# Order of the first loads and the sum of all rows in a graph-attention and slice-mixer kernel

### Which function is being tuned?

```python
def gnn(x, adj, W_gcn, W_att, a_att):           # called with layernorm(x)
    tmp = cat([0, logmap0(x)[:, 1:] @ W_gcn])
    h_in = logmap0(proj(expmap0(tmp)))
    h = h_in @ W_att
    e = h @ a_att[:128] + (h @ a_att[128:]).T
    att = softmax(where(adj > 0, e, MASK_FILL), axis=1)
    emb = proj(elu(att @ h))
    return expmap0(sigmoid(logmap0(emb)))
x = x + gnn(layernorm(x), adj, ...)
x = x + ffn(layernorm(x), W_x, W_slice, b_x, b_slice, temperature, ...)   # slice weights, mixer
```

### What was edited?

The three weights of the attention product (a_att, W_att, W_gcn) are issued on SP ahead of x, and the other seven behind x and ahead of adj; ScalarE issues none of the ten and runs one Exp ahead of its copies. GpSimd's memsets are reordered. `turn_x` and `x_statistics` of the first four blocks stand later among the products that make `Wgc`. `sum_v` of the first step becomes `sum_g`: two products, of ghi and of glo, with eight columns, the upper and the lower part of 1/w.

```diff
-        csum = sb("csum", [4, 4 * P], F32, gs)
+        csum = sb("csum", [8, 4 * P], F32, gs)
+        iw8 = sb("iw8", [P, NT // 4, 8], F32R, gs)
...
 # SP
+                sp.dma_start(a2B[:, :], a_att[P:2 * P, :].rearrange("p a -> a p").to_broadcast([P, P]))\
+                    .then_inc(s_wg, 16)
+                sp.dma_start(WAf[:, :], W_att).then_inc(s_wg, 16)
+                sp.wait_ge(s_wz, 1)
+                sp.dma_start(Wg[1:P, 1:P], W_gcn).then_inc(s_wg, 16)
             for b in range(NSB):
                 sp.dma_start(xs[:, b, :, :]..., xp_v[b, :, :, :, :]).then_inc(s_xs[b], 16)
+                sp.wait_ge(s_wz, 4)
+                sp.dma_start(WAe[1:P, 1:P], W_att[1:P, 1:P]).then_inc(s_w, 16)
+                sp.dma_start(Wx_n[:, :, :], W_x.rearrange("(h q) d -> q h d", q=HD)).then_inc(s_w, 16)
+                sp.dma_start(Wsl[:, :], W_slice).then_inc(s_w, 16)
...
 # ACT
-                act.wait_ge(s_wz, 4)
-                act.dma_start(Wg[1:P, 1:P], W_gcn).then_inc(s_wg, 16)
...
+            act.wait_ge(s_one, 1)
+            act.activation(tm[:, 7:8], ones[:, 0:1], ACT.Exp)
...
 # PE, start-up
-            for b in range(2):
-                turn_x(b)
             pe.wait_ge(s_wg, 16 * 3)
             pe.transpose(pST[:, 0:P], Wg[:, :], identf[:, :]).then_inc(s_tr, 1)
-            turn_x(2)
+            turn_x(0)
             pe.wait_ge(s_trc, 2)
             mm(pST[:, P:P + 1], WgT[:, :], v2[:, :]).then_inc(s_tr, 1)
-            turn_x(3)
+            turn_x(1)
             pe.wait_ge(s_trc, 3)
             pe.wait_ge(s_ctr, 1)
             mm(pST[:, 2 * P:3 * P], centre[:, :], Wg[:, :]).then_inc(s_tr, 1)
+            for b in range(2, 4):
+                turn_x(b)
...
 # PE, first step
+            def sum_g(c):
+                k = 4 * c
+                for half in (ghi, glo):
+                    last = mm(pL[0:8, :], iw8[:, c, :], half[:, k:k + 4, :].rearrange("p a d -> p (a d)"),
+                              start=c == 0 and half is ghi, stop=c == PARTS - 1 and half is glo)
+                last.then_inc(s_cs, 1)
...
-            def spread_v():
+            def spread_v(rows):
                 pe.wait_ge(s_csc, 1)
-                for i in range(4):
-                    last = mm(pL[:, 0:1], csum[:, i * P:(i + 1) * P], identf[0:4, i:i + 1], start=i == 0, stop=i == 3)
+                for r in range(rows):
+                    i = r % 4
+                    last = mm(pL[:, 0:1], csum[0:rows, i * P:(i + 1) * P], identf[0:rows, r:r + 1],
+                              start=r == 0, stop=r == rows - 1)
...
                         if behind == 0 and n % GPM == 0:
-                            pe.wait_ge(s_iw, 1)
-                            sum_v(n // GPM, n64[:, 17, :])
+                            pe.wait_ge(s_i8, 2)
+                            sum_g(n // GPM)
...
 # DVE, start-up
-            x_statistics(0)
             dve.wait_ge(s_wg, 16 * 3)
...
+            x_statistics(0)
             dve.wait_ge(s_tr, 2)
...
 # DVE, first step
-                dve.reciprocal(N64(17), N64(19)).then_inc(s_iw, 1)
...
                 for c in range(2):
                     lower_g(c)
+                dve.reciprocal(N64(17), N64(19)).then_inc(s_iw, 1)
+                dve.wait_ge(s_iw, 1)
+                iwv = N64(17).rearrange("p (c i) -> p c i", i=4)
+                dve.tensor_copy(iw8[:, :, 0:4], iwv).then_inc(s_i8, 1)
+                dve.wait_ge(s_i8, 1)
+                tts(iw8[:, :, 4:8], iwv, iw8[:, :, 0:4].bitcast(F32), ALU.subtract).then_inc(s_i8, 1)
```

More of the change, by code:

```diff
@@ L350, in gnn_ffn @@
         s_csc = sem("column_sums_copied")
+        s_i8 = sem("inverted_w_split")
         s_wexp = sem("w_ready")
@@ L528, in wait_sp @@
                     sp.sem_inc(sp_tick, 1)
+            with nc.allow_non_contiguous_dma(reason="small weights"):
+                sp.dma_start(a2B[:, :], a_att[P:2 * P, :].rearrange("p a -> a p").to_broadcast([P, P]))\
[3 more added lines that the diff above has]
+                sp.dma_start(Wg[1:P, 1:P], W_gcn).then_inc(s_wg, 16)
             for b in range(NSB):
@@ L532, in _ @@
                     .then_inc(s_xs[b], 16)
+            with nc.allow_non_contiguous_dma(reason="small weights"):
+                sp.wait_ge(s_wz, 4)
+                sp.dma_start(WAe[1:P, 1:P], W_att[1:P, 1:P]).then_inc(s_w, 16)
+                sp.dma_start(Wx_n[:, :, :], W_x.rearrange("(h q) d -> q h d", q=HD)).then_inc(s_w, 16)
+                sp.dma_start(Wsl[:, :], W_slice).then_inc(s_w, 16)
+                sp.dma_start(bxT[:, :], b_x.rearrange("(h q) -> q h", q=HD)).then_inc(s_w, 16)
+                sp.dma_start(bsB[:, :], b_slice.rearrange("(a g) -> a g", a=1).to_broadcast([P, G]))\
+                    .then_inc(s_w, 16)
+                sp.dma_start(tmpB[:, :], temperature.rearrange("a h b c -> a (h b c)").to_broadcast([P, H]))\
+                    .then_inc(s_w, 16)
+                sp.dma_start(obB[:, :], out_b.rearrange("(a d) -> a d", a=1).to_broadcast([P, D]))\
+                    .then_inc(s_ob, 16)
             def load_adj(s, q):
@@ L633, in _ @@
             pool.memset(Wg[:, :], 0.0).then_inc(s_wz, 1)
[L634 to L637, removed]
             pool.memset(ones[:, :], 1.0).then_inc(s_one, 1)
-            pool.memset(first_row[:, :], 0.0).then_inc(s_fr, 1)
-            pool.wait_ge(s_fr, 1)
-            pool.memset(first_row[0:1, :], 1.0).then_inc(s_fr, 1)
             pool.memset(identf[:, :], 0.0).then_inc(s_id, 1)
@@ L647, in _ @@
                                    pattern=[[-1, P]], channel_multiplier=1).then_inc(s_id, 1)
+            pool.memset(first_row[:, :], 0.0).then_inc(s_fr, 1)
+            pool.wait_ge(s_fr, 1)
+            pool.memset(first_row[0:1, :], 1.0).then_inc(s_fr, 1)
+            pool.memset(WAe[:, :], 0.0).then_inc(s_wz, 1)
+            pool.memset(isol[:, :], 0.0).then_inc(s_wz, 1)
+            pool.wait_ge(s_wz, 3)
+            pool.memset(WAe[0:1, 0:1], 1.0).then_inc(s_wz, 1)
             pool.memset(expo[:, 0, :], 0.5).then_inc(s_one, 1)
@@ L788, in _ @@
         def _(act):
-            with nc.allow_non_contiguous_dma(reason="small weights"):
-                act.wait_ge(s_wz, 4)
-                act.dma_start(Wg[1:P, 1:P], W_gcn).then_inc(s_wg, 16)
[L792 to L804, removed]
+            act.wait_ge(s_one, 1)
+            act.activation(tm[:, 7:8], ones[:, 0:1], ACT.Exp)
             def copy_xT(b):
@@ L1260, in _ @@
                 stream(0, 0, False)
-                spread_v()
+                spread_v(8)
                 zero_slices()
@@ L1294, in _ @@
                     sum_v(c, beta)
-                spread_v()
+                spread_v(4)
                 pe.wait_ge(s_gh2, 1)
@@ L1484, in _ @@
             dve.tensor_copy(WgT[:, :], pST[:, 0:P]).then_inc(s_trc, 1)
-            x_statistics(1)
+            x_statistics(0)
             dve.wait_ge(s_tr, 2)
             dve.tensor_copy(Wg[:, 0:1], pST[:, P:P + 1]).then_inc(s_trc, 1)
-            x_statistics(2)
+            x_statistics(1)
             dve.wait_ge(s_tr, 3)
             dve.tensor_copy(Wgc[:, :], pST[:, 2 * P:3 * P]).then_inc(s_trc, 1)
+            x_statistics(2)
             x_statistics(3)
@@ L1607, in _, with sum_of_all @@
             dve.wait_ge(s_flag, 1)
-            def sum_of_all():
+            def sum_of_all(rows):
                 dve.wait_ge(s_cs, NT // 4)
-                dve.tensor_copy(csum[:, :], pL[0:4, :]).then_inc(s_csc, 1)
+                dve.tensor_copy(csum[0:rows, :], pL[0:rows, :]).then_inc(s_csc, 1)
             def isolated():
@@ L1801, in _ @@
                         slice_weight()
-                sum_of_all()
+                sum_of_all(8)
                 isolated()
@@ L1843, in _ @@
             with dve.Else():
-                sum_of_all()
+                sum_of_all(4)
                 isolated()
```

### What did one profiled run look like?

How to read it: one execution, slowest core, us unless ns; L and a number is a source line. 1 busy time by engine, 2 the same in 40 slices (tenths; PEclk the granted TensorE clock), 3 DMA queues, 4 the chain that set the end, 5 groups by cost and what they waited for, 6 DMA issues and landing times.

```text
span 981.7 us, 18530 instructions
## 1 busy us (share of the span) xinstructions
PE 918.7 (94%) x5945; PEld 703.6 (72%) x5945; DVE 705.0 (72%) x1439; ACT 696.3 (71%) x1155; POOL 206.9 (21%) x152
## 2 busy tenths in 40 slices
PE   2949999999999999999999999999999998779998
PEld 2935567777676777777777777776767676558998
DVE  2999536686969696878778787869696966637334
ACT  1627659888888888797878788888888886553330
POOL 0027001031213030313222231312131404300000
PEclk9959999999999999999999999999999999899999
DMA  9728969999999999999999999999999995076843
GB/s 263 277 113 315 347 256 400 406 362 403 387 409 380 410 382 410 381 405 389 403 388 387 405 385 403 389 404 382 410 380 408 384 334 164 11 248 212 255 125 109
DMA packets 128839, 326.03 MB, mean 332 GB/s; under 512 B 7816, under 2 KB 46088, under 8 KB 128800
## 3 DMA queue, kind: packets, MB, share of 16 engines
q1 hardware_dynamic: 101872, 300.76, 80.4%
q10 hardware_dynamic: 26928, 24.76, 7.4%
HBM read 301.39 MB, written 24.12 MB: 332 GB/s over the span
## 4 chain that ended last, share of the span: by engine, by line
PE 67%; DVE 19%; issue 6%; ACT 3%; ACTq 2%; POOL 1%; DMA 1%; DVEq 0%; POOLq 0%
PE acc L1065 38%; PE pair L1065 12%; PE tp L1138 9%; PE pST L1065 5%; DVE mask L1514 4%; DVE r L1749 3%; ACT adjT L932 2%; DVE lg L1751 2%; DVE r L1758 2%; PE tp L1428 1%; DVE vst L1473 1%; PE tp L1199 1%; DMA swl<-slice_weights_scratch 1%; DVE xst L1467 1%; ACTq L796 1%
## 5 line engine op out<-in xcount | busy, mean ns | idle before, releaser
L932 ACT ACTIVATE adjT<-tp 128x1024 fp32r<-128x1024 uint8 x512 | 493.4, 1034 | 90.8 <-PE acc L1065 61.7
L1065 PE MATMUL acc<-adjT,ghi 128*128 128x512 f32 x1024 | 434.6, 424 | 14.4 <-ACT adjT L932 10.5
L1065 PE MATMUL acc<-adjT,glo 128*128 128x512 f32 x1024 | 403.3, 394 | 0.0
L1514 DVE TENSOR_SCALAR mask<-adj 128x2048 uint8<-128x2048 int32 x256 | 338.0, 1330 | 62.2 <-PE tp L1138 60.3
L1065 PEld LDWEIGHTS acc<-adjT,ghi 128*128 128x128 f32 x1024 | 193.6, 189 | 77.0 <-ACT adjT L932 24.7
L1065 PEld LDWEIGHTS acc<-adjT,glo 128*128 128x128 f32 x1024 | 194.2, 190 | 35.2 <-issue 3.6
L1138 PEld LDWEIGHTS tp<-identb,mask 128*128 128x128 bf16 x2048 | 117.9, 99 | 75.2 <-issue 62.6
L1138 PE MATMUL tp<-identb,mask 128*128 128x128 bf16 x2048 | 160.2, 222 | 2.1 <-DVE flag L1604 2.1
L691 POOL TENSOR_TENSOR sw<-es,r 128x1024 f32<-128x1024 f32 x29 | 76.5, 2638 | 170.6 <-DVE r L1760 170.6
L663 POOL TENSOR_TENSOR c<-c,expo 128x8 f32<-128x8 f32 x16 | 26.2, 1637 | 269.4 <-ACT c L850 269.4
L1749 DVE TENSOR_REDUCE r<-pair 128x16 f32<-128x1024 f32 x29 | 35.4, 1219 | 51.1 <-PE pair L1065 51.1
(11 more groups left out here) (344 smaller groups left out, 969.5 us busy)
## 6 DMA issues: line engine op xcount, KB each, us to landing
adj<-in_adj_dram SPq DMA_DIRECT2D x128, 2048.0 KB, 11.1
slice_weights_scratch<-sw ACTq DMA_DIRECT2D x15, 1024.0 KB, 12.5
swl<-slice_weights_scratch SPq DMA_DIRECT2D x11, 1024.0 KB, 6.7
xs<-in_x_dram SPq DMA_DIRECT2D x16, 256.0 KB, 12.4
xin<-in_x_dram ACTq DMA_DIRECT2D x16, 256.0 KB, 14.7
x_scratch<-x ACTq DMA_DIRECT2D x16, 256.0 KB, 10.1
inT<-slice_weights_scratch SPq DMA_DIRECT2D x4, 1024.0 KB, 7.6
out_dram<-lg SPq DMA_DIRECT2D x16, 256.0 KB, 2.5
```

Source lines behind the costliest of these rows:

```text
L932: act.activation(adjT[:, n % NAT, :], tp8[m % NTP][:, n % GPM, :], ACT.Copy, bias=-FLOOR)\
L1065: return pe.matmul(out_ap, lhsT, rhs, start=start, stop=stop)
L1514: ts(mask[:, h % NMB, :, :], adjb[q % NBUF].rearrange("p (a h j) -> p a h j", a=TA, h=MPQ)[:, :, h % MPQ, :], 0, FLOOR, ALU.is_gt, ALU.add ...
```

### What were the times without the change?

| | before |
|---|---|
| time, median of 3 runs | 984.46 us (984.02 to 984.9) |
| profiled execution | 983.5 us, its span 981.7 us |
| busy share | PE 94%, DVE 72%, ACT 71%, POOL 21% |
| chain that ended last | PE 67%, DVE 19%, issue 6%, ACT 3%, ACTq 2% |
| mean granted TensorE clock | 0.976 |
| ACT finishes issuing its ten transfers | 20.3 us |
| flag written (DVE, L1604) | 64.58 to 64.73 us |
| first aggregation product | 71.0 us |

### What was predicted before the run?

The prediction took one serial start-up chain, ScalarE's ten weight transfers then VectorE's statistics, to bound the kernel at the start, and TensorE the first step. Its sum: 984.5 - 14 - 7 + 0.5 = 964 us, range 960 to 970.

### Faster or slower?

New time over old: 0.9817, so faster.

| | before | after |
|---|---|---|
| time, median | 984.24 us (981.64 to 984.9) | 966.12 us (963.93 to 967.5) |
| profiled execution, its span | 983.5 us, 981.7 us | 963.93 us, 962.2 us |
| first V statistics of the chain start, last end | 27.18, 46.47 us | 15.80, 36.61 us |
| flag written (start) | 64.58 us | 54.72 us |
| first aggregation product | 71.00 us | 61.10 us |

The ratio of the times is 0.9817, 95% interval 0.9801 to 0.9833: the kernel is 18 us faster, 1.8% of its time. The table places the 19.5 us by which the two profiled spans differ: 9.9 us at the flag, 11.1 us more in the first step up to the copy of the sums, another 0.8 us in the steps behind it, and then 2.3 us given back in the tail, which is what follows the sixteenth step.

What follows compares the result with a forecast made beforehand.

Steps and rivals of the forecast that it cites:

- ScalarE's issuing of the ten transfers bounds the start-up, and VectorE's statistics follow gapless: Start-up: ScalarE cannot turn to its first copy before 20.3 us; VectorE's statistics then run gapless from 27.18 to 46.47 us.
- Wgc ready at 9 to 10 us, V statistics from 11.6 us, 14 us gained: Start-up: with ScalarE freed, 27 sets of 0.77 us follow from 11.6 us, ending at 32.4 instead of 46.5 us.
- 0.45 us less, times sixteen, about 7 us: First step: sixteen sums of 0.95 us become pairs of one-pass products at about 0.5 us each, about 7 us saved.
- just keeps up: First step: VectorE, about 2.8 us per mask and lower half, does not take over as limit from TensorE's new 3.05 us.
- Below 0.5 us: First step: three small operations for the eight columns and four more spreading products cost below 0.5 us together.
- The strongest way to a slower kernel: Start-up and first step: weights and adjacency queued behind x delay slice weights and first masks; about 988 us, chance slower 0.02.

### Why was the prediction right?

The forecast of 964 us named both causes rightly. Their sizes were wrong, by 4 us too much and 4 us too little, and that the sum came out near the 966.1 us measured is luck.

**What was cut.** The kernel is 18.1 us faster (ratio 0.9817) by two separate causes. ScalarE no longer spends the first 20.3 us at issuing ten weight transfers, and the attention weights come first: the flag is written 9.9 us earlier. And each of the sixteen sums of all rows takes TensorE 0.45 us in place of 0.95 us, with shorter products behind it: 57.7 us from the first aggregation product to the copy of the sums become 46.6 us. Each part run alone shows its own share: with the loads alone changed the kernel took 972.8 us, with the flag 10 us earlier and the first step nearly as before (57.3 us); with the sums alone changed it took 975.8 us, with the flag as late as before (65.5 us) and a first step of 47.3 us.

**ScalarE's issuing of the ten transfers bounds the start-up, and VectorE's statistics follow gapless: right.** The statistics on VectorE still run gapless, 0.77 us for four rows, to the end of the stage; they only begin 11.4 us earlier (27.18 to 15.80 us, with two more sets behind that point). With the three attention weights alone back on ScalarE, beside x, the flag came at 58.9 us, between the 64.6 us before and the 54.7 us after.

**"Wgc ready at 9 to 10 us, V statistics from 11.6 us, 14 us gained": the step that failed.** The folded weight Wgc was ready at 12.1 us, VectorE's statistics of V began at 15.8 us, and the flag gained 9.9 us. The forecast gave the three weights ahead of x only their time of issue, about 3 us; issuing took 1.3 us, and the transfer itself was what cost. W_gcn has 127 rows, and from 3.5 to 4.5 us the trace shows 12 GB/s with the transfer engines 0.05 busy. At that rate its 63 KB would take 5.4 us, an estimate from these two numbers. The transfer held up the weights until 8.46 us and, in the same queue, x's first block until 9.1 us. With the same bytes issued as 112 and 15 rows the weight was there at 4.37 us, the statistics began at 11.73 us, the flag came 13.9 us earlier than before, and the kernel took 958.8 us. Rows of 508 bytes from another source were as late as W_gcn (8.46 us), so the source is not what costs; the two transfers have the same short rows, so their length is not either. The Trainium skill, "DMA: Bandwidth & Descriptors", section "Why a DMA increments its semaphore by 16 and not by 1", says that a transfer is spread over the largest number of engines up to 16 that divides the slowest dimension of both its sides, and that 127 partitions go to one engine; the busy share of about a sixteenth and the run with two transfers agree. That x's blocks wait for their part on that one engine fits the trace (with short rows from another source x's data flow at 224 GB/s from 4.5 us, but TensorE still waits for x's first block until 9.1 us); it was not measured engine by engine. The one long transfer is not the whole of the miss: with it still in place the flag came at 53.4 to 54.7 us in four kernels, against 50.4 and 50.6 us without it, so it costs 3 to 4 us, and about 1 us of the changed kernel's delay goes with TensorE's slower first products of x with Wgc (1.81 us for eight, where four other kernels took 1.06 us), whose cause stays open.

**Each sum "0.45 us less, times sixteen, about 7 us": too small.** The sum itself did fall from 0.95 to 0.45 us. But the four products behind a sum fell from 1.12 to 0.93 us as well, 0.19 us that belonged to the old sum and stood in another row of the chain. Fourteen times 0.69 us (0.50 us of the sum itself and 0.19 us behind it) is 9.7 us. The last sum gives 0.5 us, since the copy follows it at once. The first round, at half clock (granted 0.50), gives 1.0 us: 0.8 us at the sum (1.80 to 1.02 us) and 0.4 us behind it, less 0.2 us for the wait on the eight columns. That makes 11.2 us, against 11.1 us measured.

**VectorE, at 2.8 us for a mask and a lower half against TensorE's 3.05 us, "just keeps up": right, with no margin.** TensorE's time for one mask, its products and its sum fell to 2.82 us (3.51 us before). With the lower half's product left out of the sum, the first step lost 1.8 us and not the 3.7 us of the products saved, and the chain turned to VectorE's masks and lower halves. With the third weight in two transfers and the sums as changed the chain went through VectorE up to 76.3 us, and the step still took 46.6 us. The average of 2.8 us for a mask and a lower half hid two phases, told in the last section.

**"Below 0.5 us" for the operations on the eight columns and the longer spreading: low.** The spreading over eight rows in place of four takes 1.88 us of TensorE in the chain in place of 0.99 us, and isol follows 0.8 us later behind the copy of the sums; the wait on the eight columns is the 0.2 us above.

**The total.** 964 us was forecast and 966.1 us measured because 4 us too much at the start-up met 4 us too little in the first step, with 2.3 us lost in the tail. About 1 us of these lies at eight products that took 4.47 us, where they took 3.43 us before: after a wait for stored slice weights TensorE's granted clock was at 1.2 GHz when they began, and at 2.4 GHz before. All the changed kernels profiled here show 4.2 to 4.5 us at this place, and a tail of 160.8 to 162.4 us against 159.7 us before, but there is only one profile of before: whether the change causes it stays open. The strongest way to a slower kernel, adjacency loads behind x that come too late, did not occur: no mask in the changed kernel's first step waited for a transfer.

### What carries over to other kernels?

An engine that issues transfers ahead of its own work is late by all of their issue times, here ScalarE by 20.3 us. A queue of an idle engine takes them, but whatever is put ahead of the main stream must itself be quick, so look at the transfer share and not only at the bytes: 63 KB in one transfer of 127 rows cost 3 to 4 us at the flag, and as 112 plus 15 rows they were there almost as early as 128 whole rows (4.37 and 4.18 us). When an instruction is made cheaper, add to its own row what the rows right behind it pay for it. And when the limiting engine is relieved, ask first how far behind the next one is.

### What did the runs show of the hardware?

One float32 sum over 512 columns takes TensorE 0.95 us at 2.4 GHz, as long as four float32r products of that width (0.97 us), and the four float32r products behind it take 0.19 us longer than behind a float32r sum.

VectorE's masks and lower halves are longer while GpSimd works on V. In the timeline of after, the same two operations before and behind the end of GpSimd's V work (81.3 us: six operations from 71.02 us, 10.27 us together):

```profile
78.89 1.51 DVE L1806 TENSOR_TENSOR glo<-V,ghi 128x508 fp32r<-128x508 f32 x1
80.33 2.05 DVE L1530 TENSOR_SCALAR mask<-adj 128x2048 uint8<-128x2048 int32 x1
82.30 0.67 DVE L1806 TENSOR_TENSOR glo<-V,ghi 128x508 fp32r<-128x508 f32 x1
82.90 1.22 DVE L1530 TENSOR_SCALAR mask<-adj 128x2048 uint8<-128x2048 int32 x1
```

Each takes 0.83 to 0.84 us more, and a pair 3.4 us in place of 1.7 us: that is why VectorE sits so near the limit in the first half of the step. The Trainium skill, "SBUF — State Buffer", section "Who interferes with whom", says that a VectorE operation with two inputs in SBUF contends with a GpSimd operation that reads SBUF; the lower half agrees (0.67 and 1.51 us). The mask has one input, and this sentence does not cover it. No run here changed GpSimd's work, so the cause is read from the overlap in time and not tested.
